# Second condition's reciprocals in four parts, the last normed quarter on VectorE, and later W_fc2 pieces at the start of the MLP

### Which function is being tuned?

```python
ada = jax.nn.silu(c) @ W_ada + b_ada
shift_msa, scale_msa, gate_msa, shift_mlp, scale_mlp, gate_mlp = jnp.split(ada, 6, axis=-1)
h = _modulate(_layernorm(x), shift_msa, scale_msa)
x = x + gate_msa * _attention(h, W_qkv, b_qkv, W_proj, b_proj)
h = _modulate(_layernorm(x), shift_mlp, scale_mlp)
mlp = jax.nn.gelu(h @ W_fc1 + b_fc1, approximate=True) @ W_fc2 + b_fc2
x = x + gate_mlp * mlp
```

### Which lines change?

The second sequence's reciprocal, one instruction of 512 columns behind project group 4 of chunk 0, becomes four of 128 columns: two behind group 5, one behind group 6, one behind group 7. Its rounding and its rest (`high`, `low`) follow later. The fourth normed quarter of each chunk but the last is computed by VectorE instead of ScalarE. In the MLP the pieces 19 and 20 (the fifth and sixth of W_fc2) are split in front of tile 5 instead of tile 3, and the three behind them in front of tiles 6, 7 and 8 instead of 4, 5 and 6. GpSimd multiplies the bias with the gate only when all nine `al` of the first chunk are done.

```diff
-    def invert(self, e, b):
+    def invert(self, e, b, cols=slice(0, CH)):
+
         e.wait_ge(self.s_si, 64 * (b + 1))
-        e.reciprocal(self.si[:, :], self.si[:, :]).then_inc(self.s_rc, 1)
+        e.reciprocal(self.si[:, cols], self.si[:, cols]).then_inc(self.s_rc, 1)
 
     def high(self, e, b):
-        e.wait_ge(self.s_rc, b + 1)
+        e.wait_ge(self.s_rc, 1 + 4 * b)
...
+    def on_vector(c, n):
+
+        return n > (1 if c == SPARE else 2)
+
...
-                if m == 4:
-                    W.invert(e, 1)
-                elif m == 8:
+                if c == 0 and n > 4:
+                    for q in ((0, 1), (2,), (3,))[n - 5]:
+                        W.invert(e, 1, slice(q * 128, q * 128 + 128))
+                elif m == 9:
                     W.low(e, 1)
...
-            elif kind == "xn" and c == SPARE and n > 1:
+            elif kind == "xn" and on_vector(c, n):
                 e.wait_ge(s_nb, c + 1)
-                e.wait_ge(s_tb, KT * c)
+                if c:
+                    e.wait_ge(s_tb, KT * c)
...
-                if (c, n) == (0, 6):
+                if (c, n) == (1, 0):
                     W.high(e, 1)
...
-            elif kind == "xn" and (c < SPARE or n < 2):
+            elif kind == "xn" and not on_vector(c, n):
...
         if m == 0:
             return range(2 * DONE, W2[0])
-        k = W2[0] + (2 * m - 2 if m < 4 else m + 2)
-        return range(k, k + (2 if m < 4 else 1)) if m < 7 else range(0)
+
+        return (range(0), range(15, 17), range(17, 19), range(0), range(0), range(19, 21), range(21, 22),
+                range(22, 23), range(23, 24))[m] if m < NT else range(0)
...
     def gpsimd(e):
         e.wait_ge(s_c, 64)
+
+        e.wait_ge(s_al, NT)
         for b in range(2):
             e.tensor_tensor(gb[:, b, :], gb[:, b, :], gt[:, b, :], ALU.mult).then_inc(s_gb, 1)
```

### What does the profiler show before the change?

The page is one execution under the profiler, slowest core; times in us unless marked ns, Lnnn a source line. Parts: engine busy times, 40 slices in busy tenths (PEclk is TensorE's granted clock), DMA queues, the critical chain, the costliest instruction groups (busy, mean ns, idle before and its releaser), DMA issues. The chain is left out here.

```text
span 3438.0 us, 46545 instructions
## 1 busy us (share of the span) xinstructions
PE 3405.4 (99%) x16991; PEld 2279.6 (66%) x16991; DVE 1976.9 (58%) x3574; ACT 1495.0 (43%) x2802; POOL 369.3 (11%) x289
## 2 busy tenths in 40 slices
PE   7999999999999999999999999999999999999999
PEld 6888854554545545454454554547988989898988
DVE  5446566676766767677676676754543343433332
ACT  3223255565655555555555555565631111211110
POOL 1000010111100000000000000015710101000000
PEclk9999999999999999999999999999999999999999
DMA  6554431211112121111211112114751212321211
GB/s 211 174 170 140 137 93 30 61 44 48 51 30 55 30 50 34 34 52 34 54 31 50 34 31 53 31 39 151 267 169 50 80 44 90 129 82 48 76 54 52
DMA packets 133110, 265.89 MB, mean 77 GB/s; under 512 B 18628, under 2 KB 39876, under 8 KB 125972
## 3 DMA queue, kind: packets, MB, share of 16 engines
q1 hardware_dynamic: 132888, 262.91, 25.2%
HBM read 164.51 MB, written 97.26 MB: 76 GB/s over the span
## 5 line engine op out<-in xcount | busy, mean ns | idle before, releaser
L1212 DVE TENSOR_REDUCE q_mx<-b_sp 128x1 f32<-128x512 f32 x1968 | 1196.3, 675 | 228.4 <-PE b_sp L1150 228.4
L1269 ACT ACTIVATE b_pt<-b_st 128x512 f32<-128x512 f32 x2009 | 1013.6, 624 | 441.4 <-PE b_st L1167 434.2
L1180 PE MATMUL b_op<-b_pt,b_vs 128*37 128x512 f32 x4096 | 929.4, 596 | 0.0
L1180 PEld LDWEIGHTS b_op<-b_pt,b_vs 128*37 128x37 f32 x4096 | 223.6, 113 | 567.5 <-issue 440.6
L2056 ACT ACTIVATE d_af<-n_pf,q_mx 128x512 f32<-128x512 f32 x140 | 96.4, 688 | 698.9 <-PE n_pf L1955 695.5
L1973 PE MATMUL d_pm<-d_vh,d_ah 128*128 128x288 f32 x1152 | 339.5, 295 | 1.4 <-DVE d_al L2008 1.4
L1974 PE MATMUL d_pm<-d_vl,d_ah 128*128 128x288 f32 x1152 | 339.4, 295 | 0.0
L1975 PE MATMUL d_pm<-d_vh,d_al 128*128 128x288 f32 x1152 | 339.3, 295 | 0.0
L1335 POOL TENSOR_TENSOR w_oc<-b_oa,b_ob 37x512 f32<-37x512 f32 x127 | 163.0, 1284 | 1589.0 <-DVE b_ob L1245 1582.9
L1150 PE MATMUL b_sp<-q_hh,q_lo 108*128 108x512 f32 x688 | 284.3, 413 | 0.9 <-PEq L954 0.8
L1167 PE MATMUL b_st<-q_qs,q_ks 110*128 110x512 f32 x697 | 275.7, 397 | 0.0
(11 more groups left out here) (345 smaller groups left out, 4758.5 us busy)
## 6 DMA issues: line engine op xcount, KB each, us to landing
qkh<-a_th SPq DMA_DIRECT2D x72, 256.0 KB, 2.0
qkl<-a_tl SPq DMA_DIRECT2D x72, 256.0 KB, 2.0
d_yi<-y SPq DMA_DIRECT2D x64, 288.0 KB, 3.0
n_oi<-hw SPq DMA_DIRECT2D x12, 1024.0 KB, 5.8
vd<-a_vx SPq DMA_DIRECT2D x8, 1184.0 KB, 6.3
b_vs<-vd SPq DMA_DIRECT2D x32, 296.0 KB, 2.8
a_x<-in_x SPq DMA_DIRECT2D x8, 1152.0 KB, 6.3
ot<-w_oc SPq DMA_DIRECT2D x128, 72.0 KB
```

The lines of the kernel that those rows point to most:

```text
L1180: ins = e.matmul(op[64 * a:64 * a + VW, :], vs[h % 2][:, 2 * j + a, :], pt[g % NP][:, a * 512:a * 512 + 512], start=j == 0, stop=j == 7)
L1212: e.tensor_reduce(mx[:, k // 4, k % 4:k % 4 + 1], sp[slot % 4][:, :], AX.X, ALU.max).then_inc(s_mx, 1)
L1269: e.activation(pt[g % NP][:, a * 512:a * 512 + 512], bank(x)[:, :], ACT.Exp, scale=SCALE).then_inc(s_p, 1)
```

### How long did it take before?

| | |
|---|---|
| time, median of 3 runs | 3441.41 us (3440.07 to 3442.69) |
| the profiled execution | 3439.68 us, span 3438.0 us |
| busy share of the span: PE, DVE, ACT, POOL | 99%, 58%, 43%, 11% |
| mean granted TensorE clock | 0.998 |
| projection stage | about 2354 to 2516 us of the span |
| first chunk of the MLP up to its first W_fc2 matmul | about 2516 to 2536 us |
| one ScalarE normed quarter (576 and 64 columns) | 2.29 us for two |
| the same on VectorE | 0.31 to 0.58 us for each of its two instructions |

### What was expected?

TensorE was taken to bound both changed stretches, busy but for single waits. The terms 1.9 + 1.0 + 1.2 + 2.3 = 6.4 us off 3441.4 gave 3435.0 us, range 3431.5 to 3439.5.

### Did it help?

The edit hardly moved the run time (-0.23%).

The changed kernel takes 3433.14 us (median of 12 runs, 3431.4 to 3437.95) against 3441.34 us (median of 12 runs, 3438.47 to 3444.3). That is 8.2 us less, a ratio of 0.9977 with a 95% interval of 0.9970 to 0.9985. The profiled execution has a span of 3430.7 us against 3438.0.

The account below looks back on a forecast made before the run.

Parts of the forecast that it names:

- The wait at chunk 1's start: Projection, chunk 1: with the reciprocal in four parts behind the turns, TensorE's wait at the projection matmuls goes, 1.9 us.
- The drop of the clock behind that wait: Projection, right behind chunk 1's wait: if the 0.64 clock over 4 us belongs to the stall, 1.4 us go; counted 1.0.
- Nothing later absorbs what is saved: Both changed stretches: TensorE is busy but for single waits, so time saved at those waits stays saved; no size of its own.
- The quarters: Projection's transposes: one normed quarter of four on VectorE runs beside the others, removing about 1.2 of 1.6 us of waits.
- The MLP's head: MLP start: with weight pieces and GpSimd's multiply later, the nine tiles end about 2.6 us earlier, of which 2.3 counted.
- The way to the slower side: Projection: VectorE's extra quarter or the reciprocals' parts delay a turn, TensorE starts chunks late, about 3448 us; slower 0.02.

### Why was the prediction right, and where a step missed?

The main cause of the 8.2 us is that TensorE, 99% busy and so the bound of the kernel, lost nearly all its waits at two places: in the projection stage the time fell from 163.86 to 158.92 us, in the head of the MLP (its first nine tiles) from 23.24 to 20.11 us, and together, less 0.79 us of a later start, that is the 7.3 us by which the spans of the two profiles differ. The forecast was 6.4 us less, 3435.0 us within 3431.5 to 3439.5; measured were 3433.14 us. Direction and range held. The ratio of 0.9977 lies beyond the 0.2% to which the forecast gave a chance of 0.43, but its interval, 0.9970 to 0.9985, reaches to both sides of that line.

**The wait at chunk 1's start (forecast 1.9 us).** VectorE's reciprocal held up the last step that prepares chunk 1 of the projection. Right as a mechanism and a size: chunk 0 went from 18.14 to 16.12 us. The forecast named the four parts and the place in one breath. With the reciprocal left in one piece of 3.33 us but moved behind the last turn, the kernel took 3433.88 us with the same ratio of 0.9977 and chunk 0 the same 16.11 us, so it was the place.

**The drop of the clock behind that wait (1.4 us, of which 1.0 counted).** In the kernel before, the granted clock of the 4 us stretch behind a wait of 1.87 us is 0.64, a mean of 2.4 and 1.2 GHz; afterwards it stays at 1.00. In eight profiles, between the start of the projection and the MLP's first W_fc2 sums, the clock fell eight times, always between 0.12 us before the end of a wait, or of a cluster of waits, of TensorE and 1.3 us behind it. But not every wait brings it: at six of nine single waits of 1.8 to 2.5 us the clock fell, at three it did not, and one of those three is a wait of 2.02 us at this very place, with the quarter's part alone. To discount the term was right. It is not shown that this one wait caused this one drop.

**"Nothing later absorbs what is saved".** This is the step that missed. The forecast priced the reciprocal at 1.9 + 1.0 us on its own. With that part alone the kernel took 3440.43 us, 1.5 us less with an interval (0.9987 to 1.0004) that includes no gain, and chunks 0 and 1 of its projection took 37.87 us against 38.02. TensorE reached the transposes of chunk 1 3.9 us earlier, while the tokens that it transposes were normed only 1.96 us earlier, since their chain starts from the load of `x`, which landed no earlier than before (GpSimd's first step on it began at 2373.06 us against 2373.21). So the saved time came back as a wait of 1.96 us, with a drop of the clock at it. With the fourth normed quarter on VectorE as well, that wait was 1.06 us, there was no drop, chunks 0 and 1 took 35.46 us and the kernel 3435.63 us, 5.7 us less. The medians alone would not show this: the three parts of the change, each alone, gave 1.5, 2.4 and 4.1 us, together 8.0.

**The quarters (1.2 us).** ScalarE norms a chunk's tokens in four quarters, and TensorE waits for the last. In the full change these waits went from 1.6 to 0.4 us, as forecast, but that agreement is in part luck. The wait is the lateness of the load of `x` behind the chunk's first matmul, less a constant: 1.38 to 1.41 us in the four runs with all quarters on ScalarE, 2.47 to 2.49 us in the four with one on VectorE (chunk 6). So the quarter is worth 1.09 us at each chunk whose load is late enough; the rest of the difference is when the load landed, 2.69 us behind the first matmul in the kernel after and 2.23 to 3.74 us in the others. In chunk 1 the quarter took away a wait that the kernel before did not have. With the quarter alone the waits stayed at 1.5 us: one of 0.57 us in chunk 3 went, one of 0.52 us in chunk 1 came, where the clock had not dropped and TensorE was early, and in chunk 6 the load came 1.07 us later than in the profile before, which ate the gain there.

**The MLP's head (2.3 us).** The mechanism held and the term was mis-sized: 3.13 us between the two profiles, and 4.1 us by the medians with the MLP's two parts alone (3437.88 us, ratio 0.9989, 0.9980 to 0.9998). The listed waits fell by 2.4 us, from 2.8 to 0.4, but every restart costs more than its listed wait: behind the wait of 1.38 us the matmuls started 1.78 us apart where 0.23 is the rule, a loss of 1.55 us. Counted so, from the starts, the waits cost 3.42 us before and 0.53 after, which is 2.89 of the 3.13 us. Of the two parts, the wait of GpSimd's multiply weighed more than the 1.04 us by which it had lengthened one VectorE pair (2.46 against 1.42): with the weight pieces moved and the multiply left in place, two other VectorE instructions grew by 2.36 us, and the head gained only 0.86 us instead of the 2.84 with both. What that wait would bring without the moved pieces no run shows.

**The way to the slower side** (VectorE late with a turn) did not come: no profile with the quarter on VectorE shows a wait at the start of a chunk that the kernel before had not.

Still open: what moves the load of `x`. In chunk 6 it was issued 6.4 to 7.3 us ahead of the chunk's first matmul, and GpSimd's first step on it began 9.4 to 10.6 us after the issue, in runs whose code there is equal or nearly so; no run isolates either. That alone makes waits between 0.2 and 2.4 us there.

### What carries over to other kernels?

When the bounding engine loses a wait, look at what it will meet next and what starts *that* chain: here a load that landed no earlier turned nearly the whole gain of one part (2.0 us) into a new wait (1.96 us) until a second part shortened the chain behind it. A long instruction that nobody needs soon should stand behind the short one that the bound waits for; to cut it in pieces added nothing here, where the engine had slack. A wait that depends on a load is compared at equal lateness of the load, not by its total in two profiles. Small GpSimd work on SBUF that is not urgent belongs where VectorE is not the one that sets the pace: with the multiply moved away, the MLP's head was 1.98 us shorter.

### What did the runs show of the hardware that was not expected?

- A 0.42 us cast and a 0.69 us subtraction of VectorE took 1.66 and 1.81 us beside two GpSimd multiplies of 128x576, and the two multiplies 3.56 us instead of 2.81: here both sides pay. In the kernel before, a pair of subtractions took 2.46 us instead of 1.42 beside them, and the multiplies their usual 2.82.
- TensorE's clock fell to half, 1.2 GHz (matmuls of 288 columns start 0.24 us apart instead of 0.13), at waits of about 2 us in six cases of nine, for 3.4 us each. One drop cost about 1.5 us: with the quarter alone TensorE was 1.93 us ahead of the kernel before when the clock fell, and 0.40 us at the next wait. Once it fell at three waits of 0.69, 0.43 and 0.43 us, once at two of 1.1 us. The kernel after, the one with the reciprocal left whole, and the one with the two projection parts had none in these stages, the last in spite of a wait of 2.42 us.
- A reciprocal of 128 columns took 0.89 to 0.93 us and one of 512 columns 3.33 us, so the four parts (1.75 + 0.93 + 0.93 us) cost 0.28 us more than the whole.
